# Cross-attention head pairs taken by couples, the first similarities moved ahead of the fourth query projection, and an own buffer with 4 KB runs for the reciprocals of the denominators

## The chip, the cores and the metric

The kernel runs on one core of one Trainium2 chip. The metric is device time in microseconds (us), lower is better. A time without a profiler is the median of several runs; a profile comes from one execution of its own, whose time is given beside its span.

## What is computed

One decoder layer on 16 sequences of 256 tokens with 256 features, in float32. Three blocks follow one another, each with a residual and a layer norm behind it:

- A memory look-up: every token gets a query of 128 features (`q`, from a compressed projection that is shared by a sequence), scores it against 8192 keys, takes the eight best, and adds the softmax-weighted sum of eight rows of a table `V`.
- Cross-attention with 16 heads of 64 features over 256 context tokens: `sim = q k^T / 8`, masked and clipped to -5..5, softmax, times `v`, then the output projection `Wo` and a bias.
- A mixture of experts over groups of 32 tokens.

```python
q = x @ Wq;  k, v = split(context @ Wkv)          # 16 heads each
sim = clip(where(mask, q @ k.T * 64**-0.5, -max), -5, 5)
out = softmax(sim) @ v
x = layernorm(x + out @ Wo + bo)
```

## The kernel before

After a stage that prepares weights, the middle part of the program goes through turns, c = -4 to 16. In a turn the cross-attention of sequence c, the look-up's scores of the sequences near c + 2, and the look-up's sums of sequence c + 1 are worked on together; all five engines have their own list of instructions, written out by hand, and wait for one another by semaphores. There is no planner; the order in the lists is the schedule. The last part (experts) follows when all turns are done.

**TensorE** (`block.tensor`) does per turn: four K projections with a score block behind each; the output projection of the sequence before (two tiles, each with two score blocks); four Q projections with a score block behind each; the shared query projection `q` of sequence c + 3; eight head pairs; four V projections with a score block behind each; two transposes. A score block is three matmuls of 512 columns in float32r (`score`). A head pair p is `sims(c, p)`, eight matmuls of one pair of heads into `sp_[0]` and `sp_[1]`, then two score blocks, then `values(c, p - 1)`, whose results go to one of two banks `pp` through a list of jobs (`JOB`, `turn_jobs`). Every second `values` also sums the denominators of four heads into the bank `den`. All K and Q projections have to be copied out before `sims(c, 0)`.

**ScalarE** copies everything out of PSUM: score blocks to `srow` (L723), the projections (`heads_out`, L732), and it computes the exponentials of a pair (L760).

**VectorE** takes eight candidates of 2048 scores with MAX8 and FIND_INDEX8 (`candidates`, L941 and L942; two buffers `srow`), merges them (`merge`, L945 to L956), adds the gathered rows (`value_sum`, L966), normalizes, and takes the reciprocal of eight heads' denominators (`den_inverse`, L991, twice a turn). The reciprocals lie in `rden`, which is another name for `eq`, a buffer of `merge`; so each waits for the other.

**GpSimd** clips the exponentials (L1166), gathers eight rows of `V` per token with eight indirect DMAs per tile of 128 tokens (`gather`, L1137), and multiplies the attention outputs with the reciprocals (L1183).

**The SP queue** stores `rden` to DRAM (L317, all 128 partitions, of which each 16 hold the same row) and reads it back in four DMAs that give every row to 64 partitions (L322, runs of 1 KB), into `kt`, whose keys are used up by then. The output projection of the next turn waits for this product.

The program's functions as far as the change touches them:

Of the kernel before, what the change touches and what calls it, by code (L numbers as in the profile page):

```python
# [14 lines left out]
P = 128  # L15
# [43 lines left out]
def turn_jobs(c):  # L59

    cross, mid, prep, out = (0 <= c + n < B for n in (0, 1, 3, -1))
    jobs = []
    if cross:
        jobs += [("K", c, j) for j in range(4)]
    if out:
        jobs += [("WO", c - 1, t) for t in range(TT)]
    if cross:
        jobs += [("Q", c, j) for j in range(4)]
    if prep:
        jobs += [("q", c + 3, 0)]  # L70
    if cross:
        jobs += [("PV", c, p) for p in range(NP)]
    if mid:
        jobs += [("V", c + 1, j) for j in range(4)]
    return jobs
# [5 lines left out]
def build(nc, x, xT, ctxT, mcol, A, AT, BmT, WimpT, WrT, comp, KmT, V, Wq, Wk, Wv, Wo, bo, ctrl, f1, fb, f2,  # L81
          ident, tie, cidx, out):
    rsc = nc.dram_tensor("den_scratch", [4, P, S], F32, kind="Internal").ap()
    scd = nc.dram_tensor("shared_compress", [B * KT, P * R], F32, kind="Internal").ap()
    x2d = nc.dram_tensor("x2_scratch", [B * S, D], F32, kind="Internal").ap()
    with ExitStack() as ctx:
# [99 lines left out]
        rden = eq[:, :, :].rearrange("p k n -> p (k n)")  # L186
# [32 lines left out]
        rsc_v = rsc.rearrange("n (e o j r) s -> n o j e r s", e=2, o=2, j=2, r=16)  # L219
# [54 lines left out]
        def _(sp):  # L274
# [22 lines left out]
            for c in TURNS:  # L297
                m, a, p = c + 1, c + 2, c - 1
                if 0 <= m < B:
                    need(sp, "ctx_lo", m)  # L300
                    sp.dma_start(ct[:, :, :], ctxT[:, :, m * S:(m + 1) * S]).then_inc(sem("ct_in"), 16)
                if 0 <= p < B:
                    need(sp, "x2_done", p + 1)
                    sp.dma_start(x2_v[p], x1[p % 2][:, :, :]).then_inc(sem("x2_stored"), 16)
                if 0 <= a + 2 < B:
                    if a + 1 >= 0:
                        job_full(sp, ("q", a + 1, 0))
                    sp.dma_start(xt[:, :, :], xT[:, :, (a + 2) * S:(a + 3) * S]).then_inc(sem("xt_in"), 16)
                    sp.dma_start(sct[:, :, :], scd_v[a + 2]).then_inc(sem("sct_in"), 16)
                if 0 <= a < B:  # L310
                    need(sp, "x1_done", TT * (a - 1) + 1)
                    sp.dma_start(acc[:, 0, :], xn_v[a, 0]).then_inc(sem("xn_in0"), 16)
                for h in range(2):
                    n = 2 * c + h
                    if 0 <= c < B:
                        need(sp, "rden_done", n + 1)
                        sp.dma_start(rsc[n % 4], rden).then_inc(sem("rden_stored"), 16)  # L317
                        sp.wait_ge(sem("rden_stored"), 16 * (n + 1))
                        need(sp, "sim_full", NP * c + 4 * h + 4)
                        for o in range(2):  # L320
# [34 lines left out]
        def _(pe):  # L355
# [127 lines left out]
            def values(c, p):  # L483
                key = ("PV", c, p)
                need(pe, "clip_done", H * c + 2 * p + 2)
                if p == 0:
                    for j in range(4):
                        job_done(pe, ("V", c, j))
                job_free(pe, key)
                for k in range(KT):  # L490
                    for o in range(2):
                        h = 2 * p + o
                        last = mm(job_bank(key)[64 * o:64 * o + 64, 0:S], vv[:, k, h * DH:(h + 1) * DH],
                                  ex[(H * c + h) % NEX][:, k, :], start=(k == 0), stop=(k == KT - 1))
                last.then_inc(full(key), 1)
                if p % 2 == 1:
                    j = p // 2
                    if j % 2 == 0:
                        need(pe, "rden_done", 2 * c + j // 2)
                    for k in range(KT):  # L500
                        for q in range(4):
                            last = mm(den[32 * q:32 * q + 32, :], sel[:, j % 2, :], ex[(H * c + 4 * j + q) % NEX][:, k, :],
                                      start=(j % 2 == 0 and k == 0), stop=(j % 2 == 1 and k == KT - 1))
                    last.then_inc(sem("den_full"), 1)

            for c in TURNS:
# [21 lines left out]
                for j in range(4):  # L528
                    if cross:
                        project(("Q", c, j), 0, 2 * j * P, x1h, x1l)  # L530
                    score(c, 8 + j)
                if prep:
                    key = ("q", a + 1, 0)
                    need(pe, "xt_in", 16 * (a + 2))
                    need(pe, "sct_in", 16 * (a + 2))
                    job_free(pe, key)
                    for k in range(KT):
                        last = mm(job_bank(key)[:, 0:S], sct[:, k, :], xt[:, k, :], k == 0, k == KT - 1)
                    last.then_inc(full(key), 1)
                for n in range(NP):  # L540
                    if cross:
                        sims(c, n)
                    score(c, 12 + 2 * n)
                    score(c, 13 + 2 * n)
                    if cross and n:
                        values(c, n - 1)
                if cross:
                    values(c, NP - 1)
# [127 lines left out]
        def _(act):  # L676
# [52 lines left out]

            def heads_out(key, to):  # L730
# [3 lines left out]
            for c in TURNS:  # L734
# [9 lines left out]
                for j in range(4):  # L744
                    if cross:
# [8 lines left out]
                for n in range(NP):  # L754
                    if cross:
                        need(act, "sim_full", NP * c + n + 1)
                        for o in range(2):
                            i = H * c + 2 * n + o
                            need(act, "den_full", (i - NEX) // 4 + 1)
                            nc.scalar.activation(ex[i % NEX][:, :, :].rearrange("p k s -> p (k s)"), sp_[o][:, :],  # L760
                                                 ACT.Exp, scale=A_SCALE).then_inc(sem("exp_done"), 1)
                    score_out(c, 12 + 2 * n)
                    score_out(c, 13 + 2 * n)
                    if cross and n:
                        key = ("PV", c, n - 1)
                        job_full(act, key)
                        nc.scalar.copy(qt[:, n - 1, :], job_bank(key)[:, 0:S]).then_inc(free(key), 1)
                    if mid and n == 1:
                        need(act, "ct_in", 16 * (m + 1))
                        nc.scalar.copy(cth[:, :, :], ct[:, :, :]).then_inc(sem("ctx_hi"), 1)  # L770
                if cross:
                    key = ("PV", c, NP - 1)
                    job_full(act, key)
                    nc.scalar.copy(qt[:, NP - 1, :], job_bank(key)[:, 0:S]).then_inc(free(key), 1)
# [71 lines left out]
        def _(dve):  # L846
# [139 lines left out]
            def den_inverse(c, h):  # L986
# [3 lines left out]
                need(dve, "idx_done", min(TT * (c + 2) + 1, TT * B))  # L990
                nc.vector.reciprocal(rden, den).then_inc(sem("rden_done"), 1)  # L991
# [7 lines left out]
            for c in TURNS:  # L999
# [123 lines left out]
        def _(pool):  # L1123
# [22 lines left out]
            for c in TURNS:  # L1146
# [9 lines left out]
                if mid:  # L1156
                    gather(m, 1, range(TOPK))
# [3 lines left out]
                for h in range(H):  # L1161
                    if cross:
# [5 lines left out]
                        last.then_inc(sem("clip_done"), 1)  # L1168
                    if mid and h == 5:
# [7 lines left out]
                for half in range(2):  # L1177
                    if cross:
                        need(pool, "rb_in", 64 * (2 * c + half + 1))
                        for n in (4 * half + 2, 4 * half + 3):  # L1180
                            job_done(pool, ("PV", c, n))
# [74 lines left out]
```

## Time and profile before

| | |
|---|---|
| median of 3 runs | 1602.0 us (1600.32 to 1606.28) |
| profiled execution | 1609.06 us, span 1607.3 us |
| TensorE matmul busy | 1426.9 us (89%) |
| TensorE weight loads busy | 1011.1 us (63%), beside the matmuls |
| VectorE busy | 1105.1 us (69%) |
| ScalarE busy | 732.6 us (46%) |
| GpSimd busy | 731.2 us (45%) |
| DMA | 119.78 MB, mean 75 GB/s |

The profile names engines PE (matmuls), PEld (weight loads), DVE, ACT, POOL and SP. The busy time of matmuls is that of overlapping spans whose ends are modelled, so where TensorE stands is read from its idle time and from the starts. The idle time in front of an instruction is given with what ended it; a releaser "issue" means that the profile shows none, "another core or an unknown queue" that the record of it is missing. The turns c = 1 to 13 reach from about 330 to 1308 us.

### The profile page before, as it was taken

How to read it: one execution, taken by the hardware profiler on the slowest of the kernel's cores; microseconds unless marked ns; L12 is line 12 of the kernel's file. 1: busy time of each engine (PE TensorE's matmuls, PEld its weight loads, DVE VectorE, ACT ScalarE, POOL GpSimd, SP SyncE). 2: the span in 40 equal slices, each digit the busy share in tenths (PEclk: the TensorE clock that was granted, in tenths of full speed). 3: DMA queues.
4: the chain of work that ended last, by engine and by line, in shares of the span. 5: the costliest groups of instructions: out<-in, count | busy, mean ns of one | idle time of the engine just before them, and what ended most of it. 6: DMA issues, size and time to landing. Idle time of an engine off the chain costs nothing.

```text
span 1607.3 us, 25592 instructions
## 1 busy us (share of the span) xinstructions
PE 1426.9 (89%) x9840; PEld 1011.1 (63%) x9840; DVE 1105.1 (69%) x1626; ACT 732.6 (46%) x1445; POOL 731.2 (45%) x1010
## 2 busy tenths in 40 slices
PE   6987678999999999989999999999999978748897
PEld 3633456667676858576766767675857565537765
DVE  1201988788877878878888888877877862117567
ACT  2224345554535454545454554535454533305454
POOL 4300244555545565456464554545555555440224
PEclk9988889999999999999999999999999999969999
DMA  7234121312131313122121212131212122143313
GB/s 263 96 112 151 36 76 40 69 47 70 47 70 48 77 52 81 51 65 73 60 73 47 70 47 70 50 68 48 79 42 75 49 61 40 27 150 114 118 57 116
DMA packets 84362, 119.78 MB, mean 75 GB/s; under 512 B 12049, under 2 KB 65937, under 8 KB 84113
## 3 DMA queue, kind: packets, MB, share of 16 engines
q1 hardware_dynamic: 66800, 67.63, 15.2%
q0 software_dynamic: 14848, 41.96, 8.9%
q10 hardware_dynamic: 2592, 8.56, 1.5%
q8 instruction: 79, 1.29, 0.3%
q14 instruction: 43, 0.34, 0.1%
HBM read 103.42 MB, written 14.68 MB: 73 GB/s over the span
## 4 chain that ended last, share of the span: by engine, by line
PE 55%; DVE 15%; DMA 7%; POOL 7%; issue 6%; ACT 4%; another core or an unknown queue 3%; SPq 2%; DVEq 0%; POOLq 0%; ACTq 0%
PE proj_bank L357 24%; PE score_bank L357 19%; PE sim_bank L357 9%; DVE cand_val L941 4%; DVE cand_idx L942 4%; POOL v_rows L1137 3%; DVE x_sum L966 3%; DMA kT<-den_scratch 3%; POOL qT_heads L1183 2%; POOL exp L1166 2%; PE score_bank L637 2%; DMA v_rows<-in_V,top_idx 1%; DMA den_scratch<-pos_onehot 1%; SPq L322 1%
## 5 line engine op out<-in xcount | busy, mean ns | idle before, releaser
L1137 POOL DMA_INDIRECT v_rows<-in_V,top_idx x256 | 245.8, 960 | 310.1 <-DVE top_idx L956 230.5
L723 ACT COPY score_row<-score_bank 128x512 f32<-128x512 f32 x512 | 298.4, 590 | 183.3 <-PE score_bank L357 115.6
L941 DVE MAX8 cand_val<-score_row 128x8 f32<-128x2048 f32 x128 | 292.1, 2282 | 122.7 <-ACT score_row L723 67.0
L1166 POOL TENSOR_SCALAR exp<-exp,exp_bound 128x256 f32<-128x256 f32 x512 | 248.7, 504 | 224.5 <-ACT exp L760 224.4
L942 DVE FIND_INDEX8 cand_idx<-cand_val,score_row 128x8 uint32<-128x2048 f32 x128 | 292.5, 2285 | 0.0
L357 PE MATMUL score_bank<-keysT_hi,qT_hi 128*128 128x512 f32 x512 | 228.0, 445 | 27.8 <-ACT score_row L723 24.8
L357 PE MATMUL score_bank<-keysT_lo,qT_hi 128*128 128x512 f32 x512 | 208.7, 408 | 0.0
L357 PE MATMUL score_bank<-keysT_hi,qT_lo 128*128 128x512 f32 x512 | 208.0, 406 | 0.0
L760 ACT ACTIVATE exp<-sim_bank 128x512 f32<-128x512 f32 x256 | 139.1, 595 | 137.0 <-PE sim_bank L357 127.0
L357 PE MATMUL sim_bank<-qT_heads,kT 64*128 64x256 f32 x1024 | 152.4, 418 | 41.9 <-ACT exp L760 17.1
L966 DVE SCALAR_TENSOR_TENSOR x_sum<-v_rows,top_weight,x_sum 128x256 f32<-128x256 f32 x256 | 144.5, 564 | 26.8 <-DMA v_rows<-in_V,top_idx 17.8
L357 PEld LDWEIGHTS sim_bank<-qT_heads,kT 64*128 64x128 f32 x1024 | 93.0, 194 | 100.0 <-issue 68.7
L357 PEld LDWEIGHTS score_bank<-keysT_hi,qT_hi 128*128 128x128 f32 x512 | 100.0, 195 | 86.0 <-issue 39.3
L357 PE MATMUL proj_bank<-exp,v 128*64 128x256 f32 x1024 | 141.2, 397 | 14.2 <-POOL exp L1166 14.1
L357 PE MATMUL proj_bank<-wo,qT_heads 128*128 128x256 f32 x512 | 121.7, 394 | 25.7 <-ACT kT L732 13.3
L357 PEld LDWEIGHTS proj_bank<-wo,qT_heads 128*128 128x128 f32 x512 | 100.1, 197 | 45.3 <-POOL qT_heads L1183 28.8
L991 DVE RECIPROCAL pos_onehot<-score_bank 128x256 f32<-128x256 f32 x32 | 56.3, 1758 | 88.4 <-PE score_bank L357 86.5
L357 PEld LDWEIGHTS score_bank<-keysT_hi,qT_lo 128*128 128x128 f32 x512 | 100.2, 196 | 24.6
L357 PEld LDWEIGHTS proj_bank<-exp,v 128*64 128x64 f32 x1024 | 62.9, 138 | 82.6 <-issue 37.8
L1183 POOL TENSOR_TENSOR qT_heads<-qT_heads,kT 128x1024 f32<-128x1024 f32 x32 | 76.6, 2395 | 75.7 <-DMA kT<-den_scratch 74.5
L357 PEld LDWEIGHTS score_bank<-keysT_lo,qT_hi 128*128 128x128 f32 x512 | 100.3, 196 | 12.8
L732 ACT COPY qT_heads<-proj_bank 128x512 f32<-128x512 f32 x64 | 37.5, 586 | 93.8 <-PE proj_bank L357 56.9
(170 smaller groups left out, 2367.6 us busy)
## 6 DMA issues: line engine op xcount, KB each, us to landing
kT<-den_scratch SPq DMA_DIRECT2D x128, 128.0 KB
comp_stage<-in_comp SPq DMA_DIRECT2D x32, 256.0 KB, 3.8
x_pair<-x_scratch SPq DMA_DIRECT2D x32, 256.0 KB, 2.7
f_quads<-in_f POOLq DMA_DIRECT2D x32, 256.0 KB, 5.9
stage<-in_KmT ACTq DMA_DIRECT2D x8, 512.0 KB, 4.5
xT_all_<-in_xT SPq DMA_DIRECT2D x4, 1024.0 KB, 10.0
xT_in<-in_xT SPq DMA_DIRECT2D x16, 256.0 KB
x_sum<-in_x SPq DMA_DIRECT2D x32, 128.0 KB, 2.0
```

The source lines that it names most:

```text
L357: return nc.tensor.matmul(o, l, r, start=start, stop=stop, skip_group_check=True)
L637: last = nc.tensor.transpose(set2[n % 3][:, c0:c0 + P], dtt[:, k, 2 * n + g // 2, :, g % 2], idn[:, :])
L723: nc.scalar.copy(srow[n // PER % 2][:, i * CB:(i + 1) * CB], scb[n % 3]).then_inc(sem("score_evac"), 1)
L732: nc.scalar.copy(to, job_bank(key)[:, :]).then_inc(free(key), 1)
L760: nc.scalar.activation(ex[i % NEX][:, :, :].rearrange("p k s -> p (k s)"), sp_[o][:, :], ACT.Exp, scale=A_SCALE).then_inc(sem("exp_done"), 1)
L941: own(nc.vector.max(cv[:, tile, cs], srow[g % 2][:, :]))
L942: nc.vector.max_index(ci[:, tile, cs], cv[:, tile, cs], srow[g % 2][:, :]).then_inc(sem("cand_done"), 1)
L966: own(nc.vector.scalar_tensor_tensor(acc[:, tile, :], vg[:, k, :], w8[:, tile, k:k + 1], acc[:, tile, :], ALU.mult, ALU.add))
L991: nc.vector.reciprocal(rden, den).then_inc(sem("rden_done"), 1)
L1137: pool.indirect_dma_start(out=vg[:, k, :], out_offset=None, in_=V_rows, in_offset=bass.IndirectOffsetOnAxis(ap=i8[:, tile, k:k + 1], axis=0))\
L1166: last = nc.gpsimd.tensor_scalar(ex[i % NEX][:, k, :], ex[i % NEX][:, k, :], ub[:, k, c:c + 1], E_LO, ALU.min, ALU.max)
L1183: nc.gpsimd.tensor_tensor(qt[:, hs, :], qt[:, hs, :], kt[:, hs, :], ALU.mult)\
```

## The change

- Head pairs are taken by twos. A couple j is: the similarities of pair 2j, the values of the two pairs before and their denominators, the similarities of pair 2j + 1, four score blocks. The values of two pairs share one bank of 512 columns, one job and one copy.
- `sims(c, 0)` and its exponentials stand ahead of the fourth Q projection; each couple waits only for the K and Q projection that it uses.
- `rden` is a buffer of its own. `den_inverse(c, 0)` stands ahead of `merge(a, 0)`, and the waits between the two are gone. The scratch for dynamic DMAs is set to 8192, where the program did not set it before.
- Of the reciprocals one row of each 16 is stored (8 KB), and two DMAs read them back with runs of 4 KB, with one semaphore per half.
- The eight gathers ahead of the clips become five; the sixth comes behind the clips of the second head, the last two behind those of the fourth.

```diff
-        jobs += [("PV", c, p) for p in range(NP)]
+        jobs += [("PV", c, j) for j in range(NP // 2)]
...
-    rsc = nc.dram_tensor("den_scratch", [4, P, S], F32, kind="Internal").ap()
+    rsc = nc.dram_tensor("den_scratch", [4, 2, 4, S], F32, kind="Internal").ap()
...
-        rden = eq[:, :, :].rearrange("p k n -> p (k n)")
+        rden = sb(work, "den_recip", [P, S])
...
-                        sp.dma_start(rsc[n % 4], rden).then_inc(sem("rden_stored"), 16)
+                        sp.dma_start(rsc_v[n % 4], rden[0:P:16, :]).then_inc(sem("rden_stored"), 16)
...
-                            for e in range(2):
-                                sp.dma_start(kt[64 * o:64 * o + 64, 4 * h + e:4 * h + e + 3:2, :],
-                                             rsc_v[n % 4, o, :, e, 0, :].unsqueeze(0).to_broadcast([64, 2, S]))\
-                                    .then_inc(sem("rb_in"), 16)
+                            sp.dma_start(kt[64 * o:64 * o + 64, 4 * h:4 * h + 4, :],
+                                         rsc[n % 4, o].unsqueeze(0).to_broadcast([64, 4, S])).then_inc(sem(f"rb_in{h}"), 16)
...
             def sims(c, p):
-                if p == 0:
-                    for j in range(4):
-                        job_done(pe, ("K", c, j))
-                        job_done(pe, ("Q", c, j))
+                if p % 2 == 0:
+                    job_done(pe, ("K", c, p // 2))
+                    job_done(pe, ("Q", c, p // 2))
...
+            def values(c, j):
+
+                key = ("PV", c, j)
+                if j == 0:
+                    for i in range(4):
+                        job_done(pe, ("V", c, i))
+                job_free(pe, key)
+                for p in (2 * j, 2 * j + 1):
+                    need(pe, "clip_done", H * c + 2 * p + 2)
+                    for k in range(KT):
+                        for o in range(2):
+                            h = 2 * p + o
+                            last = mm(job_bank(key)[64 * o:64 * o + 64, (p % 2) * S:(p % 2 + 1) * S],
+                                      vv[:, k, h * DH:(h + 1) * DH], ex[(H * c + h) % NEX][:, k, :],
+                                      start=(k == 0), stop=(k == KT - 1))
+                last.then_inc(full(key), 1)
+                if j % 2 == 0:
+                    need(pe, "rden_done", 2 * c + j // 2)
+                for k in range(KT):
+                    for q in range(4):
+                        last = mm(den[32 * q:32 * q + 32, :], sel[:, j % 2, :], ex[(H * c + 4 * j + q) % NEX][:, k, :],
+                                  start=(j % 2 == 0 and k == 0), stop=(j % 2 == 1 and k == KT - 1))
+                last.then_inc(sem("den_full"), 1)
...
                 for j in range(4):
+                    if cross and j == 3:
+                        sims(c, 0)
                     if cross:
                         project(("Q", c, j), 0, 2 * j * P, x1h, x1l)
                     score(c, 8 + j)
                 if prep:
...
+                    shared_q(a + 1)
+                for j in range(NP // 2):
+                    if cross and j:
+                        sims(c, 2 * j)
+                        values(c, j - 1)
                     if cross:
...
+                        sims(c, 2 * j + 1)
+                    for e in range(4):
+                        score(c, 12 + 4 * j + e)
                 if cross:
-                    values(c, NP - 1)
+                    values(c, NP // 2 - 1)
...
                 for j in range(4):
+                    if cross and j == 3:
+                        exps(c, 0)
                     if cross:
                         heads_out(("Q", c, j), qt[:, 2 * j:2 * j + 2, :].rearrange("p a s -> p (a s)"))
...
                 need(dve, "cand_done", NCH * (TT * batch + tile + 1))
-                need(dve, "rden_stored", 32 * (batch - 2 + tile))
...
-                need(dve, "idx_done", min(TT * (c + 2) + 1, TT * B))
-                nc.vector.reciprocal(rden, den).then_inc(sem("rden_done"), 1)
+                nc.vector.reciprocal(rden[:, :], den).then_inc(sem("rden_done"), 1)
...
                 candidates(c, 4)
+                if cross:
+                    den_inverse(c, 0)
                 if attn:
                     merge(a, 0)
-                if cross:
-                    den_inverse(c, 0)
...
                 if mid:
-                    gather(m, 1, range(TOPK))
+                    gather(m, 1, range(0, 5))
...
+                    if mid and h == 1:
+                        gather(m, 1, (5,))
+                    if mid and h == 3:
+                        gather(m, 1, (6, 7))
...
-    nc = _bacc.Bacc("TRN2", target_bir_lowering=False, num_devices=1)
+    nc = _bacc.Bacc("TRN2", target_bir_lowering=False, num_devices=1, dynamic_dma_scratch_size=8192)
```

`exps(c, p)` on ScalarE and `shared_q(batch)` on TensorE are the former code of a pair's exponentials and of the q projection, as functions; ScalarE's list follows TensorE's new order.

## Rows read from the trace of the kernel before

**Rows 1.** Busy time by stretch: us, PE, PEld, DVE, ACT, POOL, clock, DMA share.
```profile
329.99:1308.29 978.30, 929.92 (x5810) 676.01 (x5809) 791.45 (x1066) 492.66 (x985) 526.51 (x728) 0.98 0.23 61
```
**Rows 2.** Groups by line, 330 to 1300: busy, mean ns, idle before and its releasers.
```profile
L357 PE MATMUL sim_bank<-qT_heads,kT 64*128 64x256 f32 x832 | 123.3, 416 | 36.3 <-ACT exp L760 15.4 <-issue 13.7 <-ACT qT_heads L732 7.2
...
L357 PE MATMUL proj_bank<-wo,qT_heads 128*128 128x256 f32 x393 | 92.9, 391 | 8.5 <-ACT kT L732 8.5
```
**Rows 3.** TensorE in order of time, turn 6: start, us, operation, idle before.
```profile
713.99 1.02 PE L357 MATMUL proj_bank<-xT_in,sc_in 128*128 128x256 f32 x4
716.53 1.13 PE L357 MATMUL sim_bank<-qT_heads,kT 64*128 64x256 f32 x8 [1.51 <-issue]
...
755.55 0.39 PE L357 MATMUL score_bank<-keysT_hi,qT_lo 128*128 128x512 f32 x1
```
**Rows 4.** ScalarE in order of time, the same turn.
```profile
715.70 0.58 ACT L732 COPY qT_heads<-proj_bank 128x512 f32<-128x512 f32 x1 [3.04 <-remote]
...
719.54 1.09 ACT L760 ACTIVATE exp<-sim_bank 128x512 f32<-128x512 f32 x2
...
756.65 0.59 ACT L723 COPY score_row<-score_bank 128x512 f32<-128x512 f32 x1 [0.78 <-PE score_bank L357]
```
**Rows 5.** GpSimd in order of time: first and last gather of the eight.
```profile
707.90 1.02 POOL L1137 DMA_INDIRECT v_rows<-in_V,top_idx  x1 [6.99 <-DVE top_idx L956]
...
716.73 0.95 POOL L1137 DMA_INDIRECT v_rows<-in_V,top_idx  x1 [0.30 <-issue]
```
**Rows 6.** Stretches of 2 us with a low clock: first and last of eleven.
```profile
416.00:418.00 2.00, 2.00 (x5) 1.53 (x5) 1.97 (x3) 1.30 (x4) 0.33 (x1) 0.50 0.15 45
...
1250.00:1252.00 2.00, 2.00 (x7) 1.11 (x7) 0.00 (x0) 0.82 (x3) 1.64 (x4) 0.51 0.36 131
```
**Rows 7.** Chain that ended last, 700 to 860: start, us, what.
```profile
706.99 0.70 PE score_bank L357 x3
707.70 1.50 PE proj_bank L357 x12
...
794.48 2.01 PE sim_bank L357 x8
796.49 2.31 PE score_bank L357 x6
...
799.81 1.06 PE sim_bank L357 x8
800.88 1.60 PE score_bank L357 x6
...
803.48 1.00 PE score_bank L357 x16
...
808.16 1.06 PE sim_bank L357 x8
...
823.86 2.09 PE proj_bank L357 x16
```
**Rows 8.** VectorE in order of time, turn 6.
```profile
717.74 2.29 DVE L941 MAX8 cand_val<-score_row 128x8 f32<-128x2048 f32 x1 [4.27 <-ACT score_row L723]
...
739.76 0.20 DVE L947 MAX8 top_val<-cand_val 128x8 f32<-128x32 f32 x1
...
742.21 1.76 DVE L991 RECIPROCAL pos_onehot<-score_bank 128x256 f32<-128x256 f32 x1
```
**Rows 9.** Chain that ended last, behind the last turn.
```profile
1407.84 4.44 DMA kT<-den_scratch
```
**Rows 10.** DMA issues: count, KB each, us to landing.
```profile
stage<-in_KmT ACTq DMA_DIRECT2D x8, 512.0 KB, 4.5
```
**Rows 11.** TensorE in order of time, turn 0.
```profile
270.46 1.97 PE L357 MATMUL proj_bank<-exp,v 128*64 128x256 f32 x8 [4.85 <-POOL exp L1166]
```
**Rows 12.** GpSimd in order of time: two gathers behind a pause.
```profile
681.50 0.96 POOL L1137 DMA_INDIRECT v_rows<-in_V,top_idx  x1 [5.60 <-issue]
...
1210.06 0.94 POOL L1137 DMA_INDIRECT v_rows<-in_V,top_idx  x1 [6.09 <-issue]
```

More of the change, by code:

```diff
@@ L218, in build @@
         xn_v = x.rearrange("(b t p) d -> b t p d", p=P, t=TT)
-        rsc_v = rsc.rearrange("n (e o j r) s -> n o j e r s", e=2, o=2, j=2, r=16)
+        rsc_v = rsc.rearrange("n o (j e) s -> n e o j s", j=2, e=2)
         x2_v = x2d.rearrange("(b t p) d -> b p t d", p=P, t=TT)
@@ L481, in sims @@
                 last.then_inc(sem("sim_full"), 1)
[L483 to L488, printed above, removed]
+            def values(c, j):
[20 more added lines that the diff above has]
+                last.then_inc(sem("den_full"), 1)
@@ L489, in values, with shared_q @@
+            def shared_q(batch):
+                key = ("q", batch, 0)
+                need(pe, "xt_in", 16 * (batch + 1))
+                need(pe, "sct_in", 16 * (batch + 1))
                 job_free(pe, key)
                 for k in range(KT):
[L491 to L494, printed above, removed]
+                    last = mm(job_bank(key)[:, 0:S], sct[:, k, :], xt[:, k, :], k == 0, k == KT - 1)
@@ L495, in values @@
                 last.then_inc(full(key), 1)
[L496 to L504, printed above, removed]
@@ L532, in _ @@
                 if prep:
[L533 to L540, printed above, removed]
-                    if cross:
[L542 to L546, printed above, removed]
+                    shared_q(a + 1)
[3 more added lines that the diff above has]
+                        values(c, j - 1)
+                    if cross:
+                        sims(c, 2 * j + 1)
+                    for e in range(4):
+                        score(c, 12 + 4 * j + e)
                 if cross:
-                    values(c, NP - 1)
+                    values(c, NP // 2 - 1)
                 if mid:
@@ L728, in x1_hi, with exps @@
                                sp_[tile][:, 0:D].rearrange("p (k s) -> p k s", k=KT)).then_inc(sem("x1_hi"), 1)
+            def exps(c, p):
+                need(act, "sim_full", NP * c + p + 1)
+                for o in range(2):
+                    i = H * c + 2 * p + o
+                    need(act, "den_full", (i - NEX) // 4 + 1)
+                    nc.scalar.activation(ex[i % NEX][:, :, :].rearrange("p k s -> p (k s)"), sp_[o][:, :],
+                                         ACT.Exp, scale=A_SCALE).then_inc(sem("exp_done"), 1)
             def heads_out(key, to):
@@ L753, in _ @@
                     nc.scalar.copy(qth[(a + 1) % 2][:, :], job_bank(key)[:, 0:S]).then_inc(sem("q_hi"), 1)
-                for n in range(NP):
+                for j in range(NP // 2):
+                    if cross and j:
+                        exps(c, 2 * j)
+                        heads_out(("PV", c, j - 1), qt[:, 2 * j - 2:2 * j, :].rearrange("p a s -> p (a s)"))
                     if cross:
[L756 to L768, printed above, removed]
+                        exps(c, 2 * j + 1)
+                    for e in range(4):
+                        score_out(c, 12 + 4 * j + e)
+                    if mid and j == 0:
                         need(act, "ct_in", 16 * (m + 1))
@@ L771, in _ @@
                 if cross:
-                    key = ("PV", c, NP - 1)
-                    job_full(act, key)
-                    nc.scalar.copy(qt[:, NP - 1, :], job_bank(key)[:, 0:S]).then_inc(free(key), 1)
+                    heads_out(("PV", c, NP // 2 - 1), qt[:, NP - 2:NP, :].rearrange("p a s -> p (a s)"))
                 for j in range(4):
@@ L1178, in _ @@
                     if cross:
-                        need(pool, "rb_in", 64 * (2 * c + half + 1))
-                        for n in (4 * half + 2, 4 * half + 3):
-                            job_done(pool, ("PV", c, n))
+                        need(pool, f"rb_in{half}", 32 * (c + 1))
+                        job_done(pool, ("PV", c, 2 * half))
+                        job_done(pool, ("PV", c, 2 * half + 1))
                         hs = slice(4 * half, 4 * half + 4)
```

## The prediction

> **What bounds the kernel now.** I read the stretches first. From 329.99 to 1308.29, which is the thirteen turns c = 1 to 13, TensorE is busy 929.9 of 978.3 us and VectorE 791.5 [rows 1]: a turn takes 75.3 us, TensorE works 71.5 of it and VectorE 60.9. TensorE sets the pace, so a gain is a wait of TensorE, or work of its own that becomes shorter. The groups by line over 330 to 1300 say which waits there are: 36.3 us ahead of the similarities and 8.5 us ahead of the output projection; no other group waits more than 1 us [rows 2].
>
> The order of time shows where the 36.3 us lie: once a turn, behind the fourth query projection. In the turn c = 6 the q projection, which comes after it, is recorded at 713.99, and then the first similarities wait 1.51 us, to 716.53 [rows 3]. They wait for ScalarE, and ScalarE is late: it copies the fourth projection out at 715.70, 1.7 us after TensorE had gone on to q, and begins the first exponentials at 719.54, 1.9 us after the similarities are recorded to end (716.53 + 1.13) [rows 4], so that the second similarities wait too. What is special about that place is on GpSimd: eight gathers in a row, begun at 707.90 and 716.73 [rows 5]. I read it so: from about the fifth gather of a burst on, TensorE's completions are seen late, until the burst is over. The other burst of the turn has five gathers, behind the last clips; there one score block, whose last matmul takes from 755.55 to 755.94 [rows 3], is copied at 756.65 [rows 4], 0.7 us late, and TensorE doesn't wait. This is correlation: no row shows why.
>
> The wait has a second price. In eleven 2 us stretches of the thirteen turns, 416 to 1250, the granted clock is near 0.50, the lower of its two levels (1.2 GHz); nine follow this wait and two the wait ahead of the output projection [rows 6]. At the lower level the similarities take 2.01 us and two score blocks 2.31; at the higher 1.06 and 1.60 [rows 7]. One drop costs 0.95 + 0.71 = 1.66 us.
>
> **The change, part by part.** *First similarities ahead of the fourth projection.* ScalarE's exponentials of pair 0 now have the fourth projection, one score block and q ahead of the second similarities: some 3.2 us (1.50 + 0.70 + 1.02) where two score blocks gave 1.60 [rows 3, 7]. Three queues move alike (TensorE, ScalarE, and GpSimd, whose burst is cut to five with three gathers behind later clips). The exponentials take 1.1 us [rows 4], so 2 us of lateness are covered. Of 36.3 + 8.5 = 44.8 us I keep 0.5 us a turn, 6.5 in all: gain 38. Without waits the drops go too: 11 x 1.66 = 18, of which I keep one: gain 16.
>
> *Couples.* Before, two pairs cost 8.35 us, from the similarities at 799.81 to those at 808.16 [rows 7]. After: similarities 1.06, values of two pairs 2.09, denominators 1.00, similarities 1.06 and four score blocks. The surcharge is paid at the switch into scores (1.60 for two, where one inside the run of projections takes 0.70), so four cost 1.60 + 1.40 = 3.00; the sum is 8.21. Four couples save 0.5 us a turn, and the new switch from similarities to the fourth projection costs 0.2 back: 13 x 0.3 = 4 us. That four copies of scores stand behind one pair's exponentials costs nothing: ScalarE needs 1.1 + 4 x 0.6 = 3.5 us, TensorE 3.00 + 1.06 to the next similarities. The clips of a couple's second pair end about 2.6 us behind its similarities, and its values come 5 us behind them.
>
> *Own buffer, inverse ahead of the merge.* The denominators of the third couple wait for the first half's reciprocal. VectorE's stretch from the third candidates (717.74) to the merge (739.76) is 22.0 us with 0.4 idle, and the reciprocal takes 1.76 [rows 8]: 23.4 us once the merge is behind it. TensorE, from the copy of that score block to these denominators, needs q 1.0, similarities 1.06, scores 3.0, two couples of 8.21, similarities 1.06 and values 2.09, less the copy 0.6: 24.0 us. It fits by 0.6 us. With the merge still ahead (2.4 us) it would not fit. That is the next limit; the 0.5 us kept a turn stands for it.
>
> *Reciprocals stored once, 4 KB runs.* Two issues fewer of 0.65 us. The trace has no such broadcast. Bounds: no gain in landing (last issue to landing 4.44 us at the end of the loop [rows 9]), or the 512 KB load with 4 KB rows, 4.5 us from its one issue [rows 10], against 1.9 of issues + 4.44 now: 1.3 to 1.9 us. I take 1.6. Inside the loop it is hidden by V and K projections, and it is what ends the 8.5 us above; it is visible at the ends of turns 14 and 15, where TensorE has nothing else: gain 3.
> The Trainium skill (DMA: Bandwidth & Descriptors, "Anatomy of one DMA") gives a DMA some 2 us fixed plus its bytes at 436 GB/s; by that estimate the smaller store saves 0.3 us, the broadcast nothing in landing, and this part would be worth 3 us as well, but from issues and store alone.
>
> *GpSimd's clips in turns 0 and 14.* There TensorE waits for clips behind the eight gathers (4.85 us in turn 0 [rows 11]). Three gathers fewer ahead of them, at 1.25 us: about 4 us in each, gain 8.
>
> *The smaller scratch for dynamic DMAs.* Two gathers begin only 5.60 and 6.09 us after the one before, at 681.50 and 1210.06 [rows 12]; between these two lie 113 gathers. I take it for a room that has to come free. Bounds: no more pauses than before (two), or one in every burst (32). I take half the room, a pause every 56: four, of which two now fall into the burst behind the query projections. There clips have 2.4 us to spare, so 5.8 costs 3.4 us of wait and one drop, 5 us, twice; the two in the other burst delay the gathered rows, some 2.5 us each. Loss 15.
> The Trainium skill (SBUF — State Buffer, "SBUF size: 192, 224, or 256?") puts the room for descriptors at 16 KiB a partition; against the diff's 8192 that is half, as I took it.
>
> Sum: 38 + 16 + 4 + 3 + 8 - 15 = 54 us. The profiled execution took 1609.06 us (span 1607.3), so 1555; it stands 0.44% above the median of the runs, 1602.0, so the forecast is 1555 / 1.0044 = 1548 us, 3.4% faster.
>
> **Rivals.** *VectorE takes over at the third couple's denominators.* The 0.6 us are thin: one VectorE operation that waits 2 us (for gathered rows that come later, being cut off the burst) makes TensorE wait 1.5 to 2 us a turn, some 25 us: 1573. For it: VectorE works 60.9 of a turn that is to be 71. Against it: the last gathers are issued by about 722.5, and VectorE wants them at 727. Chance 0.2.
> *Nothing kept.* Waits, drops and pauses all covered: 6.5 + 2 + 15 us more: 1525. Chance 0.12.
> *The lateness isn't the burst's and goes along.* Then the second similarities wait instead, or the values do, and what is left is 8.5 + 3 + 4 + 8 - 15: about 1594, within 0.5% of before. For it: no row shows the mechanism. Against: from the second similarities on, the trace shows no lateness, though the data is still landing. Chance 0.05.
> *Slower: the smaller scratch fills in every burst.* Then GpSimd pauses 5.6 us twice a turn; the clips cost 5 us and the gathered rows 3 us of a turn, 104 us, against gains of 69: about 1637. It decides as soon as pauses cost more than 69 / 13 = 5.3 us a turn. For it: the pauses are real. Against: 113 gathers go between two of them now. Chance 0.04.
> The forecast itself, 1533 to 1562: 0.55. Some 0.04 lie in between.
>
> **Numbers.** Range 1526 to 1582: from most of "nothing kept" to the top of VectorE's case; left out are the two rivals above it and the very best. A measurement can tell about 0.5% (8 us): faster 0.92 (forecast, VectorE, nothing kept, in between), same 0.04, slower 0.04.
>
> **What the profile after would show.** Right: no group of similarities with waits of more than 10 us over the middle turns; ScalarE copies the fourth projection within 0.1 us of its last matmul; turns of about 71 us; granted clock 1.00 from 330 to 1250; pauses of GpSimd of 5 to 6 us some 56 gathers apart; TensorE's groups of scores in runs of twelve at 3.0 us. Wrong: similarities that still wait for exponentials; TensorE waiting for the reciprocal at the third denominators, or for clips at the values; pauses in every burst; VectorE over 90% busy in a turn with the gathered rows as what it waits for.

## The result, and the profile after

The changed kernel takes 1504.6 us (median of 8 runs, 1502.7 to 1510.4), the kernel before 1603.2 us in the same comparison: a ratio of 0.939, with a 95% interval of 0.937 to 0.941. The gain of 98.6 us is nearly twice the 54 that were forecast, and the time lies 21 us below the range. The profiled execution took 1507.1 us with a span of 1504.7 us, 102.6 us less than the span before.

By stretch (columns as in [rows 1]; ahead of turn 1, turns 1 to 13, behind them), the changed kernel:
```profile
0.00:322.19 322.19, 261.09 (x1204) 161.43 (x1205) 179.10 (x259) 118.71 (x212) 100.26 (x103) 0.93 0.32 104
322.19:1214.11 891.92, 891.16 (x5810) 674.25 (x5808) 758.97 (x1059) 492.61 (x933) 523.83 (x728) 1.00 0.23 64
1214.11:1504.70 290.59, 231.24 (x2828) 172.15 (x2828) 139.75 (x310) 119.91 (x237) 103.43 (x179) 0.92 0.28 88
```
In the thirteen turns TensorE is busy 891.2 of 891.9 us, at a granted clock of 1.00, its higher level; a turn takes 68.6 us where it took 75.3 [rows 1]. 86.4 us of the 102.6 come from here, 7.8 from ahead of turn 1 and 8.4 from behind turn 13. The two groups that waited [rows 2] wait no more (groups by line, 322 to 1214; busy, mean ns, idle before):
```profile
L355 PE MATMUL sim_bank<-qT_heads,kT 64*128 64x256 f32 x832 | 118.0, 402 | 0.0
L355 PE MATMUL proj_bank<-wo,qT_heads 128*128 128x256 f32 x416 | 93.8, 379 | 0.0
```
The chain that ended last runs on TensorE alone through a middle turn (start, us, what; it answers to [rows 7]):
```profile
670.74 1.42 PE proj_bank L355 x12
672.16 0.70 PE score_bank L355 x3
672.87 1.06 PE sim_bank L355 x8
673.93 1.62 PE proj_bank L355 x12
...
677.12 1.06 PE sim_bank L355 x8
678.18 3.00 PE score_bank L355 x12
681.18 1.06 PE sim_bank L355 x8
682.24 1.88 PE proj_bank L355 x16
684.12 1.00 PE score_bank L355 x16
685.12 1.06 PE sim_bank L355 x8
...
693.13 1.06 PE sim_bank L355 x8
```
The first similarities stand between the third score block and the fourth projection; a couple, from the similarities at 685.12 to those at 693.13, takes 8.01 us where it took 8.35 [rows 7]; the values of two pairs take 1.88 us. ScalarE in the same place (order of time; it answers to [rows 4]):
```profile
670.77 0.59 ACT L727 COPY score_row<-score_bank 128x512 f32<-128x512 f32 x1
...
673.96 0.59 ACT L727 COPY score_row<-score_bank 128x512 f32<-128x512 f32 x1 [0.86 <-PE score_bank L355]
674.44 1.09 ACT L739 ACTIVATE exp<-sim_bank 128x512 f32<-128x512 f32 x2
675.59 0.58 ACT L744 COPY qT_heads<-proj_bank 128x512 f32<-128x512 f32 x1
```
The lateness is not gone: the third score block ends at 672.87 in the chain and is copied at 673.96, 1.1 us later; that is behind the fifth gather, which starts at 671.93. So it is in eleven of the thirteen turns; in the other two, whose bursts begin with the gathers number 56 and 168, the first exponentials are late instead, by 1.4 us. But the exponentials from 674.44 end at 675.5, 1.6 us ahead of the second similarities (677.12), and the fourth projection (until 675.55) is copied at once. The lateness is covered, not removed.

### The profile page after: what moved, and what is told of

It is laid out like the page before. It is cut to its first block, busy times and chain, and to the rows that moved or that the text cites. A ratio compares the mean times of both kernels' runs of the same rounds, so it can differ in the third digit from the quotient of the medians.

```text
span 1504.7 us, 25372 instructions
## 1 busy us (share of the span) xinstructions
PE 1383.5 (92%) x9840; PEld 1007.8 (67%) x9840; DVE 1077.8 (72%) x1626; ACT 731.2 (49%) x1381; POOL 727.5 (48%) x1010
## 3 DMA queue, kind: packets, MB, share of 16 engines
q8 instruction: 78, 1.28, 0.3%
## 4 chain that ended last, share of the span: by engine, by line
PE 76%; DVE 16%; DMA 3%; issue 2%; ACT 2%; POOL 1%; SPq 1%; POOLq 0%; DVEq 0%; ACTq 0%
PE proj_bank L355 36%; PE score_bank L355 26%; PE sim_bank L355 10%; DVE cand_val L947 4%; DVE cand_idx L948 4%; DVE x_sum L971 3%; PE score_bank L641 2%; DMA comp_stage<-in_comp 1%; PE sim_bank L641 1%; DVE den_recip L995 1%; PE sim_bank L575 1%; POOL exp L1170 1%; POOL v_rows L1141 0%; PE sim_bank L465 0%; DMA x_pair<-x_scratch 0%
## 5 line engine op out<-in xcount | busy, mean ns | idle before, releaser
L355 PE MATMUL score_bank<-keysT_hi,qT_hi 128*128 128x512 f32 x512 | 218.4, 427 | 28.6 <-ACT score_row L727 26.0
L355 PE MATMUL score_bank<-keysT_lo,qT_hi 128*128 128x512 f32 x512 | 204.6, 400 | 0.0
L355 PE MATMUL sim_bank<-qT_heads,kT 64*128 64x256 f32 x1024 | 145.6, 403 | 8.8 <-ACT exp L739 8.8
L971 DVE SCALAR_TENSOR_TENSOR x_sum<-v_rows,top_weight,x_sum 128x256 f32<-128x256 f32 x256 | 134.8, 527 | 13.4 <-DMA v_rows<-in_V,top_idx 4.3
L744 ACT COPY qT_heads<-proj_bank 128x512 f32<-128x512 f32 x128 | 75.0, 586 | 126.8 <-PE proj_bank L355 116.4
L355 PE MATMUL proj_bank<-exp,v 128*64 128x256 f32 x1024 | 126.2, 387 | 10.0 <-POOL exp L1170 10.0
L355 PEld LDWEIGHTS sim_bank<-qT_heads,kT 64*128 64x128 f32 x1024 | 88.9, 186 | 62.5 <-issue 55.2
L355 PE MATMUL proj_bank<-wo,qT_heads 128*128 128x256 f32 x512 | 117.9, 385 | 10.6 <-POOL qT_heads L1191 10.6
L355 PEld LDWEIGHTS proj_bank<-wo,qT_heads 128*128 128x128 f32 x512 | 98.9, 193 | 25.8 <-POOL qT_heads L1191 11.0
L355 PEld LDWEIGHTS proj_bank<-exp,v 128*64 128x64 f32 x1024 | 67.4, 136 | 61.3 <-issue 19.7
L995 DVE RECIPROCAL den_recip<-score_bank 128x256 f32<-128x256 f32 x32 | 56.0, 1750 | 69.5 <-PE score_bank L355 69.5
L1191 POOL TENSOR_TENSOR qT_heads<-qT_heads,kT 128x1024 f32<-128x1024 f32 x32 | 77.0, 2405 | 22.8 <-DMA kT<-den_scratch 22.4
```

The lines of the kernel that those rows point to most:

```text
L355: return nc.tensor.matmul(o, l, r, start=start, stop=stop, skip_group_check=True)
L744: nc.scalar.copy(to, job_bank(key)[:, :]).then_inc(free(key), 1)
L971: own(nc.vector.scalar_tensor_tensor(acc[:, tile, :], vg[:, k, :], w8[:, tile, k:k + 1], acc[:, tile, :], ALU.mult, ALU.add))
L995: nc.vector.reciprocal(rden[:, :], den).then_inc(sem("rden_done"), 1)
L1191: nc.gpsimd.tensor_tensor(qt[:, hs, :], qt[:, hs, :], kt[:, hs, :], ALU.mult)\
```

## The experiments

What each run changes is shown in short form, not as it stands in the file. In the five comparisons the kernel before had medians of 1603 to 1613 us. The changed kernel was run once more:

> The changed kernel once more, on the chip of the next three, to compare them with: 1505 us.

It took 1505.8 us, beside 1504.6 above. So a run that starts from the changed kernel is compared with 1505 us, one that starts from the kernel before with 1604; less than some 5 us is not told apart.

**The burst, and what it makes late.** Cut in the kernel before, with nothing else:
```
-  gather(m, 1, range(TOPK))
+  gather(m, 1, range(0, 5))         # then (5,) behind the second head's clips, (6, 7) behind the fourth's
```


> The kernel before with one edit: the burst of eight gathers behind the query projections is cut to five, the other three behind later clips. If the lateness of TensorE's completions belongs to the sixth to eighth gather, the 36.3 us of waits ahead of the similarities and nine drops of 1.66 us go, and 8 us of clips in the first and last turns: about 1545 us. If the lateness belongs to the place and not to the number of gathers, only the clips gain: about 1595 us.

1579.3 us, ratio 0.983 (0.979 to 0.987): in between. TensorE's groups in turns 1 to 13 show why:
```profile
L357 PE MATMUL sim_bank<-qT_heads,kT 64*128 64x256 f32 x832 | 118.0, 402 | 10.0 <-ACT qT_heads L732 9.8
L357 PE MATMUL proj_bank<-wo,qT_heads 128*128 128x256 f32 x416 | 96.3, 386 | 13.7 <-ACT kT L732 13.6
```
36.3 us ahead of the similarities became 10.0, but 8.5 ahead of the output projection became 13.7: the shorter turn uncovers the transfer of the reciprocals (the row names the copy of the keys into `kT`, which waits until GpSimd's product has read the reciprocals there). The other half alone, in the kernel before:
```
 for j in range(4):
+    if cross and j == 3:
+        sims(c, 0)                  # ScalarE likewise: exps(c, 0)
     project(("Q", c, j), ...)
```


> The kernel before with one edit: the first similarities and their exponentials ahead of the fourth query projection, the burst of eight gathers kept. If three more jobs of TensorE cover the lateness, the 36 us of waits and most drops go: about 1550 us. If the lateness goes along and stops the second similarities instead, they wait 1.5 to 2 us a turn as the first did: about 1595 us.

1611.9 us, ratio 1.003 (1.001 to 1.005): no gain at all. The waits moved to two other places (same columns, turns 1 to 13):
```profile
L357 PE MATMUL score_bank<-keysT_hi,qT_hi 128*128 128x512 f32 x412 | 182.7, 444 | 16.3 <-ACT score_row L724 16.3
...
L357 PE MATMUL proj_bank<-wo,qT_heads 128*128 128x256 f32 x416 | 94.5, 381 | 8.9 <-ACT kT L741 8.8
L357 PE MATMUL score_bank<-exp,head_selector 128*32 128x256 f32 x832 | 59.6, 407 | 28.6 <-DVE pos_onehot L997 28.5
```
The third denominators now wait for the reciprocal, which still stands behind the merge: 28.6 us. From the changed kernel, the burst in one piece again:
```
-  gather(m, 1, range(0, 5))         # and (5,), (6, 7) later
+  gather(m, 1, range(TOPK))
```


> The changed kernel with the burst of eight gathers put back in one piece. If cutting the burst is what removed the lateness, the second similarities wait some 1.5 us a turn and the clock drops behind each: 13 x 3.2 = 41 us, about 1545 us. If the earlier similarities cover the lateness by themselves, only the clips of the first and last turns are later: about 1512 us.

1547.4 us, 42 more. ScalarE in order of time:
```profile
694.24 0.59 ACT L727 COPY score_row<-score_bank 128x512 f32<-128x512 f32 x1 [1.53 <-remote]
697.80 1.08 ACT L739 ACTIVATE exp<-sim_bank 128x512 f32<-128x512 f32 x2 [2.97 <-remote]
698.77 0.59 ACT L744 COPY qT_heads<-proj_bank 128x512 f32<-128x512 f32 x1
```
and TensorE:
```profile
695.67 1.03 PE L355 MATMUL proj_bank<-xT_in,sc_in 128*128 128x256 f32 x4
698.94 1.13 PE L355 MATMUL sim_bank<-qT_heads,kT 64*128 64x256 f32 x8 [2.25 <-ACT exp L739]
```
The exponentials begin 4.3 us after their similarities end, more than the cover of three jobs, and the second similarities wait 2.25 us. Leaving the earlier similarities out instead (they follow the q projection again):
```
-  if cross and j == 3: sims(c, 0)    # and exps(c, 0)
```


> The changed kernel with the first similarities and exponentials back behind the q projection (the burst stays cut). If the fifth gather's lateness of 0.5 to 1.1 us needs the cover, the first similarities wait some 0.9 us a turn, as with the burst cut alone, and the clock drops behind some: 1517 to 1530 us. If the cut burst is enough by itself, 1502 to 1505 us.

1525.1 us (1518.9 to 1528.8), 20 more; in its profiled execution, the shortest, the similarities wait 15.4 us in turns 1 to 13. So both halves are needed: the cut shortens the lateness, the earlier similarities cover what is left.

What makes it late was tried by two more. Four gathers in the burst, a single run:
```
-  gather(m, 1, range(0, 5))         # then (5,)
+  gather(m, 1, range(0, 4))         # then (4, 5)
```


> The changed kernel with the burst cut to four gathers, the fifth behind the second pair of clips. If the lateness begins with the fifth gather of a burst, ScalarE copies every score block of the query stage within 0.1 us of its last matmul (1.1 us late now at the third). If it belongs to the place, it is late there still. The time stays at 1505 us by both.

1507.7 us, and ScalarE is on time (third projection, third score block, first exponentials):
```profile
672.27 0.59 ACT L744 COPY qT_heads<-proj_bank 128x512 f32<-128x512 f32 x1 [0.95 <-PE proj_bank L355]
672.76 0.59 ACT L727 COPY score_row<-score_bank 128x512 f32<-128x512 f32 x1
673.65 1.09 ACT L739 ACTIVATE exp<-sim_bank 128x512 f32<-128x512 f32 x2 [0.30 <-PE sim_bank L355]
```
The score block is copied as soon as ScalarE is free, and the exponentials begin 0.1 us behind their similarities; in all of turns 1 to 13 it is 0.3 us at most. And eight gathers of half as many rows each, the other rows being left out:
```
+  gather(m, 1, range(TOPK), rows=64)
```


> The changed kernel with the burst of eight gathers in one piece, and each gather of that burst for 64 rows instead of 128 (half of the second tile's rows are left out). If the lateness comes from the rows in flight, it is gone and the time is that of the changed kernel and the clips of the two ends, about 1510 us. If it comes from the gathers as instructions, TensorE waits as with the burst of eight: about 1545 us.

1570.1 us: worse than the burst of eight with all rows. ScalarE's copy of the third projection waits 5.16 us,
```profile
706.57 0.59 ACT L744 COPY qT_heads<-proj_bank 128x512 f32<-128x512 f32 x1 [5.16 <-remote]
```
until the last gather, which is this on GpSimd, is over:
```profile
705.14 0.91 POOL L1141 DMA_INDIRECT v_rows<-in_V,top_idx  x1 [0.30 <-issue]
```
The third score block ends at 702.6 and is copied at 707.99, 5.4 us late. In the trace's semaphore events TensorE's increment for the third projection itself stands at 706.54, 0.03 us ahead of the copy: the increment comes late, and ScalarE acts on it at once. So the lateness goes with the gathers in a row, from the fifth on, and fewer rows don't shorten it. What in a gather makes it, and why it is longer with half the rows, stays open.

**The scratch for dynamic DMAs.** In the kernel before, alone:
```
+  dynamic_dma_scratch_size=8192
```


> The kernel before with the scratch for dynamic DMAs at 8192 and nothing else. By the prediction the two pauses of GpSimd become four, 56 gathers apart, and the time rises by 5 to 10 us: about 1610 us. By the rival (the pauses are not set by that room) the pauses are where they were or gone, and the time stays within 3 us of before.

1601.2 us, ratio 0.998 (0.996 to 1.000), and both pauses of [rows 12] are gone. What is in their place are gathers number 56, 112, 168 and 224, counted from 0, each the first of a burst; on GpSimd, number 56:
```profile
404.89 1.04 POOL L1137 DMA_INDIRECT v_rows<-in_V,top_idx  x1 [8.41 <-issue]
```
It is idle for 8.41 us ahead of it, where 6.99 is usual at this place [rows 5], 1.4 more, and as long at 168; at 112 and 224 it is 0.6 more. The changed kernel shows the same at all four. Halved once more:
```
-  dynamic_dma_scratch_size=8192
+  dynamic_dma_scratch_size=4096
```


> The changed kernel with the scratch for dynamic DMAs at 4096. If that scratch is a ring that is full every 28 gathers, and a pause is the wait for the gathers in flight at that point, GpSimd pauses 5 to 6 us at the gathers number 28, 84, 140, 196 and 252 (each the fifth of its burst), and not at 56, 112, 168 and 224 (each the first of a burst): three of the five delay clips, about 1516 us. If the room is not what makes the pauses, there are none: 1505 us.

1509.6 us. Number 140, on GpSimd:
```profile
747.18 0.95 POOL L1141 DMA_INDIRECT v_rows<-in_V,top_idx  x1 [0.30 <-issue]
750.75 0.94 POOL L1141 DMA_INDIRECT v_rows<-in_V,top_idx  x1 [2.62 <-issue]
```
All five of the expected numbers, 28, 84, 140, 196 and 252, pause 2.6 to 2.9 us where 0.30 is usual, half of what was expected; 56 and 168 come 0.8 us late, and 112 and 224 don't pause at all. So the size sets where the pauses fall, and a pause inside a burst is longer than one at its start; why it is 2.6 us here and was 5.6 in [rows 12], and why two rounds of the room cost nothing, stays open.

**The couples.** Undone in the changed kernel:
```
-  for j in range(NP // 2): sims(2j), values(j-1), sims(2j+1), four score blocks
+  for n in range(NP): sims(n), two score blocks, values(n-1)
```


> The changed kernel with the couples undone (pairs as before; the earlier similarities, the cut burst, the own buffer, the small scratch and the 4 KB runs stay). By the prediction's sum the couples are worth 0.3 us a turn: about 1508 us. By the two traces side by side (a couple from similarities to similarities takes 8.00 us after and 8.35 before) they are worth 1.3 us a turn: about 1522 us, and more if waits come up behind the pairs.

1520.1 us, 15 more. Twelve turns of it, and then of the changed kernel, take
```profile
323.09:1164.00 840.91, 840.87 (x5377) 618.02 (x5376) 704.11 (x985) 461.80 (x913) 487.60 (x672) 1.00 0.23 63
```
```profile
322.19:1148.07 825.88, 825.78 (x5377) 625.30 (x5376) 702.87 (x985) 456.55 (x865) 483.85 (x672) 1.00 0.23 64
```
that is 70.08 against 68.82 us a turn, both without a wait: 1.25 x 13 = 16.3 us. Why the values of two pairs take 1.88 us where [rows 7] had 2.09 was tried with an increment between the pairs,
```
+  if p % 2 == 0: last.then_inc(sem("first_of_couple"), 1)
```


> The changed kernel with one semaphore increment more a couple, on the last of the first pair's eight value matmuls; nobody waits for it. If an increment in the middle of a run is what made two pairs take 2.09 us before against 1.88 us after, the run costs 0.16 to 0.21 us more again: 52 x 0.16 to 0.21 = 8 to 11 us, about 1514 us. If it was the second bank or the wait for it, nothing changes: 1505 us.

(1508.0 us, the value runs still 1.88), and with two banks:
```
-  job_bank(("PV", c, j))[..., (p % 2) * S:(p % 2 + 1) * S]
+  job_bank(("PV", c, p))[..., 0:S]  # its own wait, increment and copy for each p
```


> The changed kernel with the two pairs of a couple in two banks, each with its own wait for the bank, its own increment and its own copy out (the couples stay). If the second bank with its wait is what made two pairs in a row take 2.09 us before, the run costs 0.2 us more: 52 x 0.2 = 11 us, about 1516 us. If it is not, the value run stays at 1.88 us: 1505 us.

(1506.8 us, still 1.88). So neither explains it. What does is in the trace of before itself. GpSimd, and TensorE, at the 2.09 of [rows 7]:
```profile
822.99 1.82 POOL L1166 TENSOR_SCALAR exp<-exp,exp_bound 128x256 f32<-128x256 f32 x4 [2.82 <-ACT exp L760]
```
```profile
823.79 2.16 PE L357 MATMUL proj_bank<-exp,v 128*64 128x256 f32 x16
```
The second pair's clips end at 824.81, and its first matmul starts at 824.87, 0.06 us behind them and 0.38 behind the matmul before it. So it is in all of turns 1 to 13; in the changed kernel, at the same place, it starts 1.28 us behind the clips and 0.21 behind the matmul before it. Of the 0.21 us between 2.09 and 1.88, 0.17 are therefore a wait for the clips, too short to be shown as one. With the couples undone in the changed kernel, the last two pairs of a turn take 2.10 us again, 0.05 to 0.06 us behind their clips. The chain of [rows 7] has a sign of it, a single pair's values:
```profile
798.80 1.01 PE proj_bank L357 x8
```
Two in a row at 2.09 us cost more than two apart.

**The reciprocals.** The first half's inverse behind the merge again:
```
-  den_inverse(c, 0); merge(a, 0)
+  merge(a, 0); den_inverse(c, 0)
```


> The changed kernel with the first half's reciprocal put back behind the merge. If VectorE is level with TensorE at the third couple's denominators (they wait some 0.1 us now), the 2.4 us of the merge become a wait of TensorE: 13 x 2.4 = 31 us, about 1536 us, and up to 20 us more if the clock drops behind each wait. If there is room, the time stays at 1505 us.

1542.2 us, 37 more. TensorE, turn 6:
```profile
718.83 1.95 PE L355 MATMUL proj_bank<-exp,v 128*64 128x256 f32 x16
722.61 1.07 PE L355 MATMUL score_bank<-exp,head_selector 128*32 128x256 f32 x16 [1.83 <-DVE den_recip L995]
```
In turns 1 to 13 the denominators wait 25.8 us. What the own buffer is worth by itself, without the new order, no run shows. And the old transfer, sixteen-fold store and 1 KB runs:
```
-  sp.dma_start(rsc_v[n % 4], rden[0:P:16, :])   # two broadcasts of [64, 4, S]
+  sp.dma_start(rsc[n % 4], rden[:, :])          # four broadcasts of [64, 2, S]
```


> The changed kernel with the reciprocals stored sixteen times and broadcast in 1 KB runs by four issues, as before. If the transfer is hidden by the V and K projections, only the ends of the last two turns are later, by 1.5 us each: about 1508 us. If the shorter turn has eaten that cover, the output projection waits in every turn: 1520 us or more.

1534.3 us, 29 more. GpSimd's multiply behind the transfer, turns 1 to 13, of this kernel and of the changed one:
```profile
L1193 POOL TENSOR_TENSOR qT_heads<-qT_heads,kT 128x1024 f32<-128x1024 f32 x26 | 62.5, 2405 | 70.0 <-DMA kT<-den_scratch 69.6 <-issue 0.2
```
```profile
L1191 POOL TENSOR_TENSOR qT_heads<-qT_heads,kT 128x1024 f32<-128x1024 f32 x26 | 62.7, 2410 | 6.1 <-DMA kT<-den_scratch 5.8
```
From the second reciprocal's end to its multiply it is 11.5 us with 1 KB runs and 6.7 with 4 KB (medians of 16 turns); behind the last turn, with no gathers beside it, 8.6 and 6.3. Of the 4.9 us between them inside the loop the store takes 0.9, the two issues more 1.4, and the time from the end of the last issue to the multiply 2.6 (6.2 against 3.6). What TensorE waits for it is less than GpSimd's idle time. Ahead of the output projection, turns 1 to 13, in the run with 1 KB runs:
```profile
L357 PE MATMUL proj_bank<-wo,qT_heads 128*128 128x256 f32 x416 | 94.5, 380 | 7.9 <-ACT kT L746 7.9
```
The denominators wait another 4.5 us there, and the thirteen turns take 911.0 us for 891.9; this profiled execution was the shortest of the run, 1530.5 us.

**A try at more.** TensorE is the bound throughout, so the projections in twos were to save switches:
```
-  project(0), score, project(1), score, ...
+  project(0), project(1), score, score, ...
```


> The changed kernel with the K, Q and V projections in twos, each two followed by two score blocks, instead of one and one: six switches from projection to scores and back fewer a turn. In the trace such a switch costs 0.1 to 0.2 us (a projection of twelve matmuls takes 1.42 us with score blocks between, ten of its starts lie 0.12 us apart): 13 x 6 x 0.1 to 0.2 = 8 to 16 us, about 1493 us. If the semaphore increment at the end of a projection costs as much as the switch, no gain: 1504 us.

1507.9 us: nothing. Two projections take 2.84 us, and two score blocks 1.40, exactly twice 1.42 and 0.70; there was no switch to save at that place:
```profile
949.14 2.84 PE proj_bank L355 x24
951.98 1.39 PE score_bank L355 x6
```
No run here beats the changed kernel.

## Why the prediction was wrong

It found the right place, but several terms of its sum failed. The bound (TensorE, held up behind the burst) and the cover were read rightly. The 0.6 us of margin at the third denominators came out at 0.39 in most turns, and in turns 0, 2, 9 and 13 they wait for the reciprocal. VectorE and TensorE in turn 6 of the changed kernel:
```profile
697.93 1.74 DVE L995 RECIPROCAL den_recip<-score_bank 128x256 f32<-128x256 f32 x1
```
```profile
700.06 1.07 PE L355 MATMUL score_bank<-exp,head_selector 128*32 128x256 f32 x16
```
That the margin nearly held is partly luck: both of its sides were shorter than forecast, VectorE's 22.8 us for 23.4 and TensorE's 23.2 for 24.0. The rival with VectorE was 0.4 us from coming true, and the run with the inverse behind the merge shows its price, 25.8 us of waits; the clock and the ends take it to 37. Against the sum of 54 us, by its own steps (span, us):

- *The smaller scratch*: forecast a loss of 15, measured nothing (alone in the kernel before, 0.998 of its time). This is the step that failed as a mechanism. The count (a pause every 56 gathers) came out; the price did not. The pauses of [rows 12], 5.6 and 6.1 us, belong to a second and a third gather of a burst, behind ones just issued; with 56 to a round the pause falls on the first gather of a burst, with nothing just issued ahead of it, and costs 1.4 us or less, and TensorE doesn't wait for it. The forecast took the price with it and never asked which gather would pay. The Trainium skill (SBUF — State Buffer, "SBUF size: 192, 224, or 256?") has 16 KiB a partition for this room, of which 8192 is half; the rounds of 113 and 56 gathers agree with that.
- *Couples*: forecast 4, measured 16.3. The term mis-sized is the values of two pairs: 2.09 us from a row that held a wait for clips, 1.88 in the changed kernel, 52 times 0.21 us, 10.9 us. The scores came as forecast, 3.00 us for four.
- *Waits*: forecast 38 of 44.8, measured 48.4 to 0.8 [rows 1, 2], 47.6. The 0.5 us kept a turn as allowance were not needed, and smaller groups lost most of their 3.6 us too.
- *Clock*: forecast 16. TensorE's busy time fell by 929.9 - 891.2 = 38.8 us; less the couples, 22.5 are left for it. The mean granted clock of these turns, 0.981 before rounding, allows for some 19 us of that at most (an estimate: half of the time at the lower level); so the eleven drops cost at most 1.7 us each, near the forecast, none was kept, and 3.5 us or more have another source, which no run shows.
- *Ends*: forecast 4 ahead and 3 + 4 behind, measured 7.8 and 8.4. In part this is not what was forecast: in turn 0 TensorE waits 3.1 us for clips where it waited 4.85 [rows 11], and 1.95 for the reciprocal where it waited for none.

The differences, 15 + 12.3 + 9.6 + 6.5 + 5.2, are the 48.6 us between 54 and 102.6. The rival "nothing kept" (1525) was the nearest; it lacked the couples, the ends, the smaller waits and the clock's rest.

One term and the sum itself stood for something else than was thought. The transfer of the reciprocals was priced at 3 us, 1.6 a landing, and called hidden inside the loop; there it is 4.9 us shorter, and without that the run takes 29 us more, as the shorter turn no longer hides it. The Trainium skill ("DMA: Bandwidth & Descriptors", "Anatomy of one DMA") has a DMA that GpSimd issues cost 2 us and its bytes; carried over to these, which SP issues, nothing would be gained in landing. The runs differ from that: of the 4.9 us, 2.6 lie behind the last issue, for the same bytes broadcast. The Trainium skill ("DMA: Bandwidth & Descriptors", "Queues, rings and completion order") has each DMA engine turn between the queues packet by packet; that the whole gap is 4.9 us beside the gathers and 2.3 without them agrees with it, though no run here shows the engines' turns themselves. And the sum added up parts that don't add: alone the cut burst gained 25 us and the earlier similarities nothing, while each part, left out of the whole, costs 15 (couples), 20 (earlier similarities), 29 (store and 4 KB runs), 37 (inverse) or 42 (burst). These five make 143 us of a gain of 99. The couples shorten TensorE's own work; each of the other four removes a limit that stands close behind the others.

## What to carry to other kernels

Before a price is taken from a row, ask whether the row holds a wait and who would pay in the new order: the 2.09 us and the 5.6 us were both prices of another situation. When a loop is freed of a wait, the next limits come up within a few us (here the reciprocal at 0.4 us and its transfer at 5), so a change that lifts them together gains far more than its parts, and a part tried alone proves little. Long runs of gathers are best broken up, here after four, ahead of anything whose completions another engine needs at once.

## What the runs showed of the hardware

From the fifth of a row of gathers on GpSimd, TensorE's completions reach ScalarE late: by up to 1.4 us with five gathers, up to 4.3 with eight and some 5.4 with eight of half as many rows each, until the row is over; with four they reach it at once. Fewer rows don't help, fewer gathers in a row do. The room for dynamic DMAs that this program gets without setting one goes round every 113 gathers of 128 rows, one of 8192 every 56 and one of 4096 every 28. A round that ends inside a burst costs GpSimd a pause of 2.6 to 6.1 us, one that ends between bursts 1.4 us or less; 56 gathers are seven bursts, so that the smaller room had the cheaper pauses.
